# A third buffer for the weighted-edge tile, a fourth taken from the rounded-operand ring

## The diff under test

`ew` gets three buffers in place of two, and `mov_hi` three in place of four. The tile of `ew` takes as many more bytes as that of `mov_hi` gives back. Item c of `ew` now waits for the low part of item c - 3 in place of c - 2, and item s of `mov_hi` for the products and the low part of item s - 3 in place of s - 4. Nothing is computed in another way.

```diff
-RING_HI, RING_LO, ADJ_PAIRS = 4, 3, 3
+RING_HI, RING_LO, RING_EW, ADJ_PAIRS = 3, 3, 3, 3
...
-        ew = sb("ew", [P, 2, N])
+        ew = sb("ew", [P, RING_EW, N])
...
-                if c >= 2:
-                    two = NT * plan.pos[plan.cos_order[(c - 2) // NT]] + (c - 2) % NT
-                    wait_low(dve, two)
-                nc.vector.scalar_tensor_tensor(out=ew[:, c % 2, :], in0=gram[:, c % 2, :],
+                if c >= RING_EW:
+                    old = c - RING_EW
+                    wait_low(dve, NT * plan.pos[plan.cos_order[old // NT]] + old % NT)
+                nc.vector.scalar_tensor_tensor(out=ew[:, c % RING_EW, :], in0=gram[:, c % 2, :],
...
-                    src = ew[:, c % 2, :]
+                    src = ew[:, c % RING_EW, :]
...
-                    nc.gpsimd.tensor_tensor(mov_lo[:, s % RING_LO, cols], ew[:, c % 2, cols],
+                    nc.gpsimd.tensor_tensor(mov_lo[:, s % RING_LO, cols], ew[:, c % RING_EW, cols],
```

## The computation

```python
# x: (8, 1024, 128), adj: (8, 1024, 1024), all float32
h = relu(layernorm(x))
x = x + relu(concat([h, einsum('bid,bij->bjd', h, adj) / degree]) @ W.T + b)
h = relu(layernorm(x))
for i, (W, b) in enumerate(params):            # three convolutions
    h = h @ W + b
    nh = h / maximum(norm(h), 1e-12)
    cos = einsum('bij,bkj->bik', nh, nh)       # 1024 x 1024
    ew = adj * cos
    h = einsum('bpq,bqc->bpc', ew, h)          # relu after it, not in the last
x = x + h
```

## Where the time went without the edit

| | |
|---|---|
| median of 3 runs | 873.41 us (872.15 to 875.1) |
| profiled execution | 870.82 us, span 869.0 us |
| granted TensorE clock, mean | 0.976 |
| TensorE matmul busy | 767.5 us (88%) |
| GpSimd busy | 575.2 us (66%) |
| VectorE busy | 550.3 us (63%) |
| ScalarE busy | 487.6 us (56%) |

### Profiler output for the unedited kernel

One profiled execution on the slowest core, in us unless ns is written; L12 is line 12 of the kernel. 1 busy time (PEld: TensorE's weight loads), 2 busy tenths in 40 slices (PEclk: granted clock), 3 DMA queues, 4 the chain that ended last, 5 costly groups with the idle time before them and its releaser, 6 DMA issues.

```text
span 869.0 us, 11328 instructions
## 1 busy us (share of the span) xinstructions
PE 767.5 (88%) x3712; PEld 625.1 (72%) x3712; DVE 550.3 (63%) x1092; ACT 487.6 (56%) x1081; POOL 575.2 (66%) x452
## 2 busy tenths in 40 slices
PE   4658879998899999998899999999899999999996
PEld 4546667787687778777777787777677787787775
DVE  5465545666878655575878765576787855555553
ACT  6444535475684555556667554457568454555352
POOL 1105379783656787786374878887273878877885
PEclk9889999999999999999999999999999999999998
DMA  9950200003452260001543450000443420000001
GB/s 352 409 212 1 73 0 2 1 1 127 164 170 98 97 218 2 1 1 49 194 146 122 146 196 21 1 1 1 156 184 122 146 74 1 0 1 2 1 0 49
DMA packets 34251, 76.89 MB, mean 88 GB/s; under 512 B 1296, under 2 KB 17680, under 8 KB 34192
## 3 DMA queue, kind: packets, MB, share of 16 engines
q1 hardware_dynamic: 34192, 76.16, 24.7%
HBM read 71.96 MB, written 4.19 MB: 88 GB/s over the span
## 4 chain that ended last, share of the span: by engine, by line
PE 39%; ACT 16%; POOL 16%; DVE 15%; issue 11%; DMA 2%; ACTq 0%; POOLq 0%; DVEq 0%
POOL mov_lo L736 13%; PE ysum L384 13%; PE gram L364 13%; PE stage L407 7%; DVE ew L457 7%; ACT squares L698 5%; PE ysum L393 5%; ACT mov_hi L618 3%; POOL sta_lo L748 3%; ACT val L635 3%; ACT ht_hi L686 2%; PE stage L409 2%; ACT yt L668 2%; DMA adj_sb<-in_adj 1%; DVE mov_lo L466 1%
## 5 line engine op out<-in xcount | busy, mean ns | idle before, releaser
L736 POOL TENSOR_TENSOR mov_lo<-ew,mov_hi 128x512 fp32r<-128x512 f32 x384 | 490.1, 1304 | 242.4 <-ACT mov_hi L618 215.8
L618 ACT ACTIVATE mov_hi<-ew 128x1024 fp32r<-128x1024 f32 x192 | 202.9, 1058 | 308.1 <-DVE ew L457 287.3
L457 DVE SCALAR_TENSOR_TENSOR ew<-gram,rnorm,adjt_sb 128x1024 f32<-128x1024 f32 x192 | 244.4, 1279 | 175.8 <-PE gram L364 89.5
L384 PE MATMUL ysum<-mov_hi,sta_hi 128*128 128x512 f32 x512 | 174.9, 412 | 42.6 <-ACT yt L668 28.2
L393 PE MATMUL ysum<-mov_lo,sta_hi 128*128 128x512 f32 x512 | 163.2, 399 | 23.7 <-POOL mov_lo L736 17.5
L384 PE MATMUL ysum<-mov_hi,sta_lo 128*128 128x512 f32 x512 | 165.9, 395 | 0.0
L384 PEld LDWEIGHTS ysum<-mov_hi,sta_hi 128*128 128x128 f32 x512 | 90.9, 190 | 69.3 <-issue 45.6
L393 PEld LDWEIGHTS ysum<-mov_lo,sta_hi 128*128 128x128 f32 x512 | 96.0, 188 | 57.4 <-POOL mov_lo L736 30.9
L364 PE MATMUL gram<-ht_hi,ht_lo 128*128 128x512 f32 x384 | 124.2, 395 | 1.5 <-DVE ew L457 1.5
L364 PE MATMUL gram<-ht_lo,ht_hi 128*128 128x512 f32 x384 | 124.4, 395 | 0.0
L364 PE MATMUL gram<-ht_hi 128*128 128x512 f32 x384 | 123.8, 394 | 0.0
(11 more groups left out here) (43 smaller groups left out, 616.7 us busy)
## 6 DMA issues: line engine op xcount, KB each, us to landing
adj_sb<-in_adj SPq DMA_DIRECT2D x32, 1024.0 KB, 6.2
adjt_sb<-in_adj_t SPq DMA_DIRECT2D x32, 1024.0 KB, 4.9
x_sb<-in_x SPq DMA_DIRECT2D x8, 512.0 KB, 5.4
out<-x_sb SPq DMA_DIRECT2D x8, 512.0 KB, 3.3
cst<-in_consts SPq DMA_DIRECT2D x1, 640.0 KB, 5.2
```

Source lines behind the costliest of these rows:

```text
L384: mm = nc.tensor.matmul(ysum[:, part], sta[:, q * P:(q + 1) * P], mov_hi[:, s % RING_HI, part], start=(q == 0 and sta is hi), stop=False)
L457: nc.vector.scalar_tensor_tensor(out=ew[:, c % 2, :], in0=gram[:, c % 2, :], scalar=rnorm[plan.cos_index[f, g] % 4][:, q:q + 1], in1=adjt_ ...
L618: nc.scalar.activation(mov_hi[:, s % RING_HI, :], src, ACT.Copy).then_inc(hi_done, 1)
L736: nc.gpsimd.tensor_tensor(mov_lo[:, s % RING_LO, cols], ew[:, c % 2, cols], mov_hi[:, s % RING_HI, cols].bitcast(F32), ALU.subtract)\
```

## On the chip

Change in run time: -2.4%.

The changed kernel took 853.16 us (median of 4 runs, 849.82 to 857.37) against 873.07 us before: ratio 0.9764, 95% interval 0.9742 to 0.9786. The forecast was 855 us, between 847 and 864.

What follows compares the result with a forecast made beforehand. The prediction took TensorE, busy for 88% of the span, to bound the kernel, so only its idle time could go. About 15 boundary waits of 1.2 us, 18 us, led to an expected 855 us, between 847 and 864.

Steps and rivals of the forecast that it cites:

- The wait of 1.17 us goes, about 15 times: Boundaries between two convolution phases: TensorE's idle 1.17 us before its first product goes; 15 times about 1.2 us is 18 us.
- `yt` can start near 321.7: At the profiled phase boundary: the copy to `yt`, starting at 323.44 before, can start near 321.7, before the cosines end.
- The later work of the phase moves forward with it: Convolution phase after the boundary: later work hangs on TensorE's own products, so it should move forward too; no separate size.
- A further `ew` buffer gives GpSimd no speed: TensorE's waits for GpSimd, 17.5 us, stay: GpSimd runs without gaps there, and another `ew` buffer does not speed it.
- The smaller `mov_hi` ring costs little: `mov_hi` with fewer buffers: little cost, as `ew` already waits for the low part of s - 3 in convolutions.
- The way to a slower time: Sum phases: ScalarE held behind VectorE's low parts, 3 us in each of 8, 24 us, ending near 879 us; slower: 0.05.

## Afterwards

### Why the prediction was right

**The cause.** The gain of 19.9 us hangs on one wait in eight. In a convolution phase `ew` of item 1 of the next phase reused the buffer of item 7, the last of this one, so it waited until GpSimd had finished that item's low part. ScalarE's `mov_hi` of item 1 stood in front of the copy of the finished sums, in program order, and TensorE's first product of the next phase waited for the copy. With the third `ew` buffer, TensorE's waits for the copy fell from 28.2 us (23 places) to 13.0 us (10 places). Putting that wait back for item 1 alone, with the third buffer left to the other seven items, gave 872.53 us, a ratio to the kernel before of 1.0007 (0.9991 to 1.0023): all of the gain was lost. Moving the copy ahead of `mov_hi`, with two `ew` buffers as before, took away the same 13 waits and gave 859.46 us. So all of the gain needs that wait gone. Taking away what it costs at the boundary, and little else, gave some 12 or 13 us of it in two ways (with the copy moved, and with the third buffer for items 0 and 1 only: 858.58 us); of the rest, a second wait, told below, is at least a part.

**"The wait of 1.17 us goes, about 15 times": right, and 13 times.** The wait for the copy went whole at 13 boundaries between convolution phases. Measured between the last products of successive phases, twelve of them gave 1.24 to 1.53 us each, 17.2 us together. The thirteenth gave its share back (a phase of 30.01 us in place of 28.71 us, see the last section). The first boundary, a fourteenth, gave 3.19 us: there the new phase waited for the low part of its stationary operand, which GpSimd makes behind the copy (3.48 us before, 1.86 us after). That is 1.6 us; the other 1.6 us is a stretch of 3.4 us behind that wait in which the kernel before had a granted clock of 0.52, mostly the 1.2 GHz level (119.8 to 123.2), and the changed kernel 1.00. The kernel with the shorter `mov_hi` ring alone had the same wait of 3.48 us without that stretch, and took 29.60 us for the step in place of 31.21 us, so this part of the difference may be chance. With -0.26 us from the rest, in which single phases differ by up to 1.5 us either way, that is 17.2 + 3.19 - 1.30 - 0.26 = 18.8 us, the difference of the two profiled spans (869.0 and 850.2 us). The forecast sum, 15 times 1.2 us = 18 us, took two boundaries too many, and left out the restart, about 0.24 us at a boundary, and the larger first step. These errors offset each other: that the sum came so close is partly luck.

**"`yt` can start near 321.7": right in its offset.** That was 0.60 us after the start of the last product of the phase (321.10); in the changed kernel it was 0.60 us (314.57 to 315.17).

**"The later work of the phase moves forward with it": right in most phases.** A phase between two such boundaries became shorter by the whole gap, 27.30 to 25.88 us, so nothing later in it was waiting for something that stayed where it was.

**"A further `ew` buffer gives GpSimd no speed": incomplete.** Waits of TensorE for low parts stayed, 17.5 and 18.5 us, as forecast, and the prediction counted no other gain. But with the third buffer used by items 0 and 1 only, the kernel took 858.58 us, some 5 us more than with all. Removing the wait for the copy alone uncovers the next limit, in the three phases that also prepare the next graph: `ew` of item 6 waits for a low part, the norms wait behind it, and TensorE stands still 1.5 us for `mov_hi` of item 7. The kernel with the moved copy has the same three stalls (1.49 to 1.53 us). With the third buffer for items 0 and 1 only, such a phase took 29.5 us, and 27.4 us where all items may run ahead: 2.1 us, three times, is 6.3 us, and the profiled spans differ by 6.1 us (856.3 and 850.2). That the two agree is partly chance, since one of the three phases of the changed kernel was disturbed. With the third buffer for all items in those phases as well, the kernel took 859.35 us, with two of the three phases disturbed by another stall; the size of this part is therefore read from single phases, and no total confirms it.

**"The smaller `mov_hi` ring costs little": right.** Alone it gave 872.37 us, ratio 1.0005 (0.9986 to 1.0024). The way to a slower time, sum phases held up by that ring, did not occur.

### What to carry to other kernels

When an engine works in program order, look at what stands in front of the instruction that others wait for: a wait that is harmless by itself (77.2 us of VectorE's time, most of it free) costs time where the critical copy is queued behind its result. Either another buffer or another place in the program takes that cost away; the copy moved, without any memory, gave 12 of the 20 us. Before a buffer is moved from one ring to another, check for the ring that shrinks whether its wait is already implied by others; here, by the order of the program, it was for the convolution phases, and the lost buffer cost nothing that could be measured (872.37 us against 871.97 us).

### What the runs showed of the hardware

A tiny VectorE operation was held up, in some places and not in most, for as long as GpSimd worked without a pause. The changed kernel, VectorE and GpSimd, in an undisturbed phase and in the disturbed one 200 us later:

```profile
369.69 0.37 DVE L488 SCALAR_TENSOR_TENSOR pair<-rec,var 128x8 f32<-128x8 f32 x1
...
569.62 4.09 DVE L488 SCALAR_TENSOR_TENSOR pair<-rec,var 128x8 f32<-128x8 f32 x1
```

```profile
564.95 8.74 POOL L736 TENSOR_TENSOR mov_lo<-ew,mov_hi 128x512 fp32r<-128x512 f32 x7
```

Both inputs of this operation lie in SBUF, 8 elements per partition each. With GpSimd idle it took 0.17 us; with GpSimd busy mostly 1.0 us, and it then ended with the GpSimd operation under way, though the next one followed at once. So it was here, beside GpSimd operations from 358.73 to 360.02 and from 359.98 to 361.28:

```profile
359.01 1.03 DVE L488 SCALAR_TENSOR_TENSOR pair<-rec,var 128x8 f32<-128x8 f32 x1
```

At 569.62 it took 4.09 us and ended at 573.71, just after the last of GpSimd's operations in a row, of which the line shows seven, ended at 573.69. In the other phase it began 3.35 us after the last product's start, just as here, and got through in 0.37 us. Behind the long one, ScalarE waited 3.90 us for the result, and TensorE 1.48 us and 0.50 us. The two long ones in the kernel that uses the third buffer for items 0 and 1 and for all items of those three phases (4.09 and 4.10 us) also ended 0.02 to 0.03 us after GpSimd's run. In the profiled execution before, the longest such operation was 1.10 us. The long one stands in three of the six such phases of the two kernels in which all items of the phase may run ahead, and in none of the fifteen of the five other kernels, where no such operation of the whole run took over 1.34 us. So the freedom that the third buffer gives there seems to open the way to this stall as well; what decides when it strikes is not shown.

The Trainium skill, page "SBUF — State Buffer", section "Who interferes with whom", says that a VectorE instruction with two SBUF inputs contends with a GpSimd instruction that reads SBUF. This agrees with these rows (0.17 us alone, 1.0 us beside GpSimd). The Trainium skill, the same page, section "SBUF: two separate sides", says that whichever of the two starts first gets the shared port pair for the whole instruction, and the other waits. By that VectorE would get in after one GpSimd instruction, and at 359.01 it did. One here took about 1.26 us (8.74 us for seven), and the 4.09 us span three of them and part of a fourth: at 569.62 VectorE did not get in between instructions that followed each other without a pause. That the port pair is what held it is read from the times at which the two ended, and was not tried by itself.

The changed kernel's runs lie further apart (849.82 to 857.37 us) than those of the kernel before (872.15 to 875.1 us). A stall that strikes some of the three phases and not others would do that, but only the profiled executions show it, and it was not tried by taking the operation away.
